# Graph stage laid out anew (neighbour product ahead of the attention, scores on block-diagonal operands filled by DMA), key rows in eight 256 KB transfers

## The diff under test

The score products no longer take 32x32 blocks: the differences are kept by head, four transfers of each batch copy the rows of each quarter of the partitions into a zeroed buffer (`apart`), and one matmul over 128 rows makes four quarters' scores. The linear map is applied to the differences first (`values`), from two fp16 parts of a scaled weight, ACT keeps the products, and the attention is one fp32 product per column and quarter, which DVE reads with the scale. The transposes of the differences, the two fp16 halves of the weights and the separate output product are gone. The softmax and the block transpose of the short last batch run on its own slots only. Centre features come by DMA from the normalised input. The key rows come one method at a time. The order on TensorE is scores, attention of two steps ago, values; in a run's first step attention, values, scores.

```diff
-def load_rows(sp, d, w, s, b, n):
+def load_rows(sp, d, w, s, b, n, m):
     sem = (s.rows0, s.rows1)[n % 2]
-    sp.dma_start(w.row_hi[:, n % 2], bcast_rows(d.keys_hi, b)).then_inc(sem, 16)
-    sp.dma_start(w.row_lo[:, n % 2], bcast_rows(d.keys_lo, b)).then_inc(sem, 16)
+    sp.dma_start(w.row_hi[:, n % 2, m], bcast_row(d.keys_hi, b, m)).then_inc(sem, 16)
+    sp.dma_start(w.row_lo[:, n % 2, m], bcast_row(d.keys_lo, b, m)).then_inc(sem, 16)
...
+            def set_apart(q):
+                sp.wait_ge(s.x16, q + 1)
+                if q >= 2:
+                    sp.wait_ge(s.scored, q - 1)
+                for c in range(NCH):
+                    rows = slice(HD * c, HD * (c + 1))
+                    sp.dma_start(w.apart[rows, q % 2, c, :], flat(w.x16[rows, q % 2])).then_inc(apart(q), 16)
...
+            for step in range(steps):
+                r, k, done, last = at_step(step)
+                if step < NQ:
+                    set_apart(step)
+                if k < METHODS and r in (1, 2):
+                    j = NS + r - 1
                     sp.wait_ge(s.ranked, METHODS * NCH * (j - 1))
-                load_rows(sp, d, w, s, (it * (NS * PAIRS) + NS + j) & (LAT - 1), j)
+                    load_rows(sp, d, w, s, (it * (NS * PAIRS) + NS + j) & (LAT - 1), j, k)
...
-            def low_half(q):
...
-            def keep_mixed(q, h):
...
+            def keep_values(q, n):
...
+                act.copy(w.values[:, q % 2, us[0] * cols:(us[-1] + 1) * cols],
+                         g.ps[:, 4 + i % 2, 0:len(us) * cols]).then_inc(s.vkept, 1)
...
             for step in range(steps):
                 r, k, done, last = at_step(step)
-                high_half(step - 1)
-                keep_mixed(step - 2, 0)
...
                 put_in_place(step - 1)
-                if not last:
-                    keep_mixed(step - 2, 1)
+                for n in range(2):
+                    keep_values(step, n)
                 if step < NQ:
                     act.wait_ge(s.shifted, step + 1)
...
+                for n in range(2, 4):
+                    keep_values(step, n)
...
-                pe.matmul(g.ps[:, 0, :], g.swap[:, :], w.raw[:, :], start=True, stop=True).then_inc(s.swapped, 1)
+                for h in range(HEADS):
+                    if h == 2:
+                        pe.wait_ge(s.centre, made(r))
+                    for c in range(NCH):
+                        ins = pe.matmul(g.ps[HD * c:HD * (c + 1), h // 2, (h % 2) * F_COLS:(h % 2 + 1) * F_COLS],
+                                        g.pick[:, h, :], w.raw[:, P * c:P * c + F_COLS], start=True, stop=True,
+                                        skip_group_check=True)
...
-            def turn(q):
...
+            def scores(q):
...
+                for u in range(nu):
+                    bank, at = base + u // 4, u % 4 * P
+                    for h in range(HEADS):
+                        ins = pe.matmul(g.ps[HD * h:HD * (h + 1), bank, at:at + P], w.x16[:, q % 2, h, u, :],
+                                        custom(w.apart[:, q % 2], (h * U_MAX + u) * HD,
+                                               [[HEADS * U_MAX * HD, NCH], [1, HD]]),
+                                        start=False, stop=(u % 4 == 3 or u == nu - 1), skip_group_check=True)
...
+            def values(q):
...
+                    for u in us:
+                        at = (u - us[0]) * cols
+                        for part in range(2):
+                            for h in range(HEADS):
+                                ins = pe.matmul(g.ps[HD * h:HD * (h + 1), 4 + i % 2, at:at + cols],
+                                                w.x16[:, q % 2, h, u, :], w.wnei[l][:, part, h, :], start=(part == 0),
+                                                stop=(part == 1), skip_group_check=True)
...
-            def outputs(q):
+            def attention(q):
...
+                if q:
+                    pe.wait_ge(s.taken, q)
+                for u in range(BATCH_U[q % NB]):
+                    for c in range(NCH):
+                        row, at = c * o % P, c * o // P * 256 + u * HD
+                        slot = u * NCH + c
+                        ins = pe.matmul(g.ps[row:row + o, 6, at:at + HD],
+                                        w.values[:, q % 2, slot * o:(slot + 1) * o],
+                                        w.fullT[:, q % 2, HD * slot:HD * (slot + 1)], start=True, stop=True,
+                                        skip_group_check=True)
...
-                attention(step - 2, 0)
                 if step < NQ:
-                    turn(step)
-                    scores(step)
+                    if k == 0:
+                        attention(step - 2)
+                        values(step)
+                        scores(step)
+                    else:
+                        scores(step)
+                        attention(step - 2)
+                        values(step)
+                else:
+                    attention(step - 2)
...
-                dve.transpose(w.fullT[:, q % 2, :], flat(w.full[:, q % 2]).bitcast(F32)).then_inc(s.attn, 1)
+                dve.transpose(w.fullT[:, q % 2, 0:HD * slots(q)], w.full[:, q % 2, 0:HD * slots(q)]).then_inc(s.attn, 1)
...
-                keep_outputs(step - 3)
+                keep_outputs(step - 2)
```

More of the change, by code:

```diff
@@ L40 @@
 F_LEFT = KNN // 2
-F_COLS = F_LEFT + DIM + 8
+F_COLS = P + KNN
+C_COLS = P + 2
+RAW_COLS = F_LEFT + DIM + F_LEFT
 TAIL = KNN // 2 - 1
@@ L326, in graph_weights @@
     with ExitStack() as st:
[L327 to L334, removed]
+        s = semaphores(nc, st, "gw", "loaded step zeroed multiplied largest turned range spread")
+        scratch, rows = flat(w.values), flat(w.row_hi)
+        lin = [scratch[0:64, 1024 * l:1024 * (l + 1)] for l in range(2)]
+        conv = [scratch[0:64, 2048 + P * l:2048 + P * (l + 1)] for l in range(2)]
+        bias = [scratch[0:64, 2304 + l:2305 + l] for l in range(2)]
+        size = [HEADS * NCH * o for o in OUTS]
+        cf = [rows[:, 1024 * l:1024 * l + size[l]] for l in range(2)]
+        nf = [rows[:, 2048 + 1024 * l:2048 + 1024 * l + size[l]] for l in range(2)]
+        zeroed = (w.x16, w.apart, w.raw, w.sorted, w.centre, w.centre16, w.full)
         with nc.Block() as block:
@@ L347, in _ @@
             def _(pool):
-                for t in zeroed[3:]:
+                for t in zeroed[2:]:
                     pool.memset(flat(t), 0.0).then_inc(s.zeroed, 1)
@@ L353, in _ @@
             def _(pe):
-                pe.wait_ge(s.loaded, 16 * 9)
+                pe.wait_ge(s.loaded, 16 * 10)
                 for l in range(2):
[L356 to L359, removed]
+                    for n in range(2 * HEADS):
+                        pe.matmul(g.ps[:, l, n * OUTS[l]:(n + 1) * OUTS[l]], lin[l][:, P * n:P * (n + 1)],
+                                  conv[l][:, 0:OUTS[l]], start=True, stop=True)
+                    ins = pe.matmul(g.ps[:, 2 + l, 0:1], conv[l], bias[l], start=True, stop=True)
                 ins.then_inc(s.multiplied, 1)
+                for l in range(2):
+                    pe.wait_ge(s.largest, l + 1)
+                    pe.transpose(g.ps[0:1, 4, 0:P], w.scale[:, l:l + 1], g.ident[:, :]).then_inc(s.turned, 1)
+                    pe.wait_ge(s.range, l + 1)
+                    pe.matmul(g.ps[:, 5, 0:1], w.ones[:, :], w.top[:, :], start=True, stop=True).then_inc(s.spread, 1)
             @block.vector
@@ L364, in _ @@
                 link = chain(dve, s.step)
-                for t in zeroed[0:3]:
+                for t in zeroed[0:2]:
                     dve.memset(flat(t), 0.0).then_inc(s.zeroed, 1)
@@ L368, in _ @@
                 dve.wait_ge(s.zeroed, len(zeroed))
+                link(dve.memset(w.ones[:, :], 1.0))
                 for l in range(2):
[L370 to L376, removed]
+                    o, products = OUTS[l], [g.ps[:, l, half * HEADS * OUTS[l]:] for half in range(2)]
+                    link(dve.tensor_copy(w.bias[:, l:l + 1], g.ps[:, 2 + l, 0:1]))
+                    for product, whole in zip(products, (cf[l], nf[l])):
+                        link(dve.tensor_tensor(custom(whole, 0, [[NCH * o, HEADS], [o, NCH], [1, o]]),
+                                               custom(product, 0, [[o, HEADS], [0, NCH], [1, o]]),
+                                               custom(w.quarters[:, :], 0, [[0, HEADS], [1, NCH], [0, o]]), ALU.mult))
+                    whole, parts = cf[l], w.wcen[l]
                     for p in range(3):
@@ L422, in _ @@
                 for x in range(NS):
-                    load_rows(sp, d, w, s, x, x)
+                    for m in range(METHODS):
+                        load_rows(sp, d, w, s, x, x, m)
             @block.vector
@@ L442, in graph_layers @@
         release(nc, s)
-        s = semaphores(nc, st, "graph", "gathered centred raw swapped sorted x16 turned xT scored packed shifted exped normed high low placed attn part "
```

(151 more changed lines are left out.)

259 lines of the change are left out of this document (102 added, 157 removed).

## The program it belongs to

```python
def _get_graph_features(feats, inds_list, perm, W_lin, b_lin, k=K):
    ...
    for inds in inds_list:
        neigh = gather(feats, inds)
        gf = jnp.concatenate([jnp.broadcast_to(center, (B, N, k, C)), neigh - center], axis=-1)
        per_method.append(gf)
    ...
    x16 = x.astype(jnp.float16).astype(jnp.float32)
    qh = x16.reshape(B * N, k, nheads, headdim)          # headdim 32
    scores = jnp.einsum('bihd,bjhd->bhij', qh, qh) / np.float32(np.sqrt(headdim))
    attn = jax.nn.softmax(scores, axis=-1)
    out = jnp.einsum('bhij,bjhd->bihd', attn, qh).reshape(B * N, k, total)
    fused = out @ W_lin.T + b_lin
```

## Baseline

| quantity | value |
|---|---|
| device time, median of 3 | 4370.47 us (4367.32 to 4372.9) |
| the profiled execution | 4372.17 us |
| span of its profile | 4370.4 us |
| PE, DVE, ACT, POOL busy over the span | 75%, 64%, 53%, 25% |
| DMA moved | 99.88 MB |

### Profiler output for the unedited kernel

How to read it: one execution, slowest core, us unless ns; L and a number is a source line. 1 busy time by engine, 2 the same in 40 slices (tenths; PEclk the granted TensorE clock), 3 DMA queues, 4 the chain that set the end, 5 groups by cost and what they waited for, 6 DMA issues and landing times. The chain is left out here.

```text
span 4370.4 us, 132890 instructions
## 1 busy us (share of the span) xinstructions
PE 3270.2 (75%) x58640; PEld 1915.1 (44%) x58640; DVE 2792.8 (64%) x5345; ACT 2324.9 (53%) x3825; POOL 1099.6 (25%) x1561
## 2 busy tenths in 40 slices
PE   0177776776767777677775698998998998998855
PEld 0144443444444444444443333554554554554343
DVE  6578876788767887678776383654555555553052
ACT  0375664757647676475663123665665665663020
POOL 0233332333323232233330221222222322321000
PEclk6556666566665766667666899999999999998856
DMA  0200001000010000100000211000000000001100
GB/s 18 85 23 4 24 3 43 23 3 24 4 43 22 10 17 3 43 23 21 6 4 13 83 48 40 22 12 12 22 12 12 22 12 12 22 12 40 49 0 25
DMA packets 27689, 99.88 MB, mean 23 GB/s; under 512 B 7979, under 2 KB 9520, under 8 KB 18775
## 3 DMA queue, kind: packets, MB, share of 16 engines
q1 hardware_dynamic: 27094, 91.12, 5.9%
HBM read 86.55 MB, written 4.55 MB: 21 GB/s over the span
## 5 line engine op out<-in xcount | busy, mean ns | idle before, releaser
L1787 DVE RECIPROCAL at_R<-at_R 128x512 f32<-128x512 f32 x128 | 429.2, 3353 | 319.6 <-ACT at_R L1741 319.6
L578 POOL TENSOR_TENSOR a_x<-a_sorted,a_centre 128x240 f16<-128x240 f32 (+1 forms) x768 | 444.1, 608 | 386.7 <-ACT a_sorted L633 306.7
L809 PE MATMUL ps<-a_fullT,a_xT 32*32 32x64 f16 x22016 | 343.8, 223 | 243.5 <-DVE a_fullT L940 142.4
L643 ACT COPY a_att<-ps 128x512 f32<-128x512 f32 (+1 forms) x704 | 369.9, 578 | 253.0 <-PE ps L809 250.6
L828 PE MATMUL ps<-a_att,a_wnei 128*64 128x256 f32 (+3 forms) x3072 | 416.9, 522 | 67.3 <-ACT a_att L643 27.3
L1626 POOL TENSOR_SCALAR at_pr<-at_pr,at_sum 128x544 f32<-128x544 f32 x128 | 210.4, 1644 | 921.5 <-DVE at_sum L1809 921.5
L656 ACT ACTIVATE a_full<-a_pair,g_own 128x640 f16<-128x640 f16 x576 | 438.3, 837 | 2.6 <-POOL a_pair L601 2.6
L809 PEld LDWEIGHTS ps<-a_fullT,a_xT 32*32 32x32 f16 x22016 | 235.3, 107 | 443.6 <-issue 194.8
L919 DVE TENSOR_REDUCE a_e<-ps 128x320 f32<-128x960 f32 x192 | 221.3, 1153 | 286.4 <-PE ps L786 286.2
L601 POOL TENSOR_TENSOR a_pair<-a_e,a_pair 128x320 f16<-128x320 f32 x192 | 172.5, 898 | 862.7 <-ACT a_pair L664 862.7
L786 PEld LDWEIGHTS ps<-a_x 32*32 32x32 f16 x22016 | 203.0, 95 | 188.0 <-issue 181.9
(11 more groups left out here) (421 smaller groups left out, 7046.5 us busy)
## 6 DMA issues: line engine op xcount, KB each, us to landing
a_row_hi<-scratch_keys_hi SPq DMA_DIRECT2D x18, 1024.0 KB, 4.7
a_row_lo<-scratch_keys_lo SPq DMA_DIRECT2D x18, 1024.0 KB, 6.8
g_xn<-in_ctxT SPq DMA_DIRECT2D x17, 1024.0 KB, 4.9
pl_wq<-in_wq SPq DMA_DIRECT2D x8, 1024.0 KB, 6.5
po_wo<-in_wo SPq DMA_DIRECT2D x8, 1024.0 KB, 4.8
e_wb<-in_e_wb SPq DMA_DIRECT2D x2, 1024.0 KB
ca_wk<-in_wk SPq DMA_DIRECT2D x1, 2048.0 KB, 15.2
ca_wv<-in_wv SPq DMA_DIRECT2D x1, 2048.0 KB, 19.4
```

The source lines that it names most:

```text
L578: ins = pool.tensor_tensor(custom(w.x16[:, q % 2], HD * c, [[4 * HD, nu], [KNN, 3], [1, KNN]]), custom(w.sorted[:, r % 2], P * c + at, [[3 ...
L643: ins = act.copy(custom(w.att[:, q % 2], 2 * (2 * bank * U_MAX + us[0]) * HD, [[2 * U_MAX * HD, 2], [1, 2 * len(us) * HD]]), custom(g.ps[: ...
L809: ins = pe.matmul(g.ps[HD * a:HD * (a + 1), 4 + c % 2, at:at + 2 * HD], w.xT[rows, q % 3, u, HD * a:HD * (a + 1)], weights[rows, 2 * HD * ...
L1787: link(dve.reciprocal(t.R[:, j % 2, :], t.R[:, j % 2, :]))
```

## Measured

Change in run time: +0.68%.

The kernel takes 4402.28 us against 4371.68 us before it: slower, ratio 1.0068, 95% interval [1.0054, 1.0081], some 30 us. The prediction was 4260 us.

The account below looks back on a forecast made before the run. The prediction took DVE, the busiest engine in the graph loop, and the waits it feels as the bound; 80 + 50 + 30 - 48 = 112 us saved from 4370 gave 4258, stated as 4260 us, range 4080 to 4440.

Parts of the forecast that it names:

- short last batch of each run: On DVE: 3 columns of 8 no longer cost full transpose, reduction and softmax; about 2.5 us in each of 32 runs, 80 us saved.
- the wait for the output product: On DVE: about 50 of 62 us of waiting should go, since that product now runs early in its step.
- scores issued first: On TensorE: should save some 30 us of DVE's score wait outside the boundaries.
- Smaller key transfers are hidden either way: Key row loads: the smaller transfers were claimed to be hidden, with no time booked for them.
- the hop at the boundaries: Transfer into the block-diagonal buffer between last difference and first score: about 1.5 us more, 32 times, 48 us added.
- The rival that did not come: TensorE in layer 1: 2.5 us more in 86 full batches, 215 us against 112, 4470 us; slower had chance 0.27.

## Looking back

### Why the prediction was wrong

The prediction was 112 us faster; the kernel is 30 us slower. The main cause of the measured outcome is that the first scores of each of the 32 runs (a run is one row in one graph layer, six batches) wait longer, mostly behind the DMA copies that now stand between the differences and the score products. DVE's waits there rose from 240 to 432 us, which swallowed the 192 us that DVE gained elsewhere (84 of work, 62 of waits for the output product, 46 of waits for scores inside runs). With 26 us more of weight preparation ahead of the loop, 30 us are left over. The experiments show the copies' part: another order of issue at the start of a trip gave back 39 us, and leaving out the copies of each run's first batch gave a further 72, so 111 us hang on the copies and on what is queued ahead of them.

**What DVE gains was right in sum, not term by term.** The prediction booked 80 us for the short last batch of each run, 50 for the wait for the output product and 30 for scores issued first, 160 in sum. The short batch is worth 2.2 us a run by the rows, 71 in all, and putting it back over all slots cost 56 us, so 80 was too much. The product wait fell by 62 us, and no wait for scores is left inside a run, 46 us. Not booked: DVE's other work got cheaper too. The rank count fell from 811 to 757 ns and the placing from 455 to 348 ns, while the new form of the output addition rose from 378 to 435. The traces show these sizes; which part of the change made the first two shorter was not tried.

**The step that failed first: "Smaller key transfers are hidden either way."** The prediction put nothing on the queue at the start of a trip. There the block-diagonal copies of the first batch stand on the same queue behind 16 key and 12 feature transfers. The differences were ready at 772.3 us and their copies were issued at 788.2. From the last difference operations to the first score reduction the four trip starts took 4.3 us before and 22.2 after, on average: 71 us in all, where the 1.5 us that the prediction put on each boundary make 6. With only the eight transfers of the first key row left ahead and the rest spread behind, the kernel took 4359.75 us, ratio 0.9978 [0.9967, 0.9988]: the sign of the result turns on the order of issue alone, 39 us. Undoing the split into 256 KB alone gave 20 us, moving the features alone 18. The split is only one part of it: the prediction asked when the key rows are needed and not what is queued behind them.

The Trainium skill, "DMA: Bandwidth & Descriptors", section "Queues, rings and completion order", says that each DMA engine takes the descriptors of a queue in order. The traces agree: with the feature transfers moved away, a copy issued right behind 4 MB of key rows needed 9.9 us to the reduction that waits for it, 6.0 at a boundary inside a trip, with no key rows just ahead.

**The term that was mis-sized: 48 us for the hop at the boundaries.** The prediction put 1.5 us on each of 32 boundaries for the transfer into the block-diagonal buffer. At the 28 boundaries inside trips, the ordinary ones, the time from the last difference operations to the reduction grew by 2.6 us on average, 72 us; with the 71 of the trip starts that is 143 us, not 48. Leaving out the copies of each run's first batch, on the kernel with the new order of issue, gave 72 us (ratio 0.9813), and the score waits fell by 71: time and idle time went one to one. Of the 4.3 us from issue to the mask product that opens the score sums, value products cover 1.7 in a layer 0 run and 3.7 in a layer 1 run; the four copies are issued one after another, 2.76 us for four at a trip start.

The waits at the 28 ordinary boundaries grew by more than the hop, 117 us, 4.2 each. Another 35 us of it is DVE being done earlier than before, measured against the gather of the next run's features, and only behind the 12 layer 1 runs: there it now waits 9.9 us on average, 3.4 before. The remaining 10 lie between that gather, once ACT keeps it, and the last difference. The prediction took its 4.7 us from a boundary between two layer 0 runs, where DVE's wait grew least.

The Trainium skill, "DMA: Bandwidth & Descriptors", section "Rules for kernel authors", advises to coalesce small transfers, those under 64 KB being mostly overhead. These copies are 64 KB each, just at that bound, with a median of 2.0 us from issue to landing here; four merged into one were not tried, so no run here shows what that would give.

**A step that was missing: the preparation.** Scale, reciprocal and two parts of the weights form a serial chain, and the first key row is asked for at 170.85 us instead of 147.77. With the later landing it is 26 us, read from the two traces and not tried by a run.

**The rival that did not come.** It was feared that TensorE would bind in layer 1, with 5.2 us of weight loads for a batch. DVE never waits for scores inside a run, and a train of 64 such loads took between 1.95 and 3.5 us. TensorE's own waits ahead of the attention are for DVE, 437 us:

```profile
L854 PE MATMUL ps<-a_fullT,a_values 128*32 128x32 f32 (+1 forms) x11008 | 332.0, 245 | 440.1 <-DVE a_h L980 437.0
```

Only at the start of a layer 1 run does its order of work show: the value products, 3.6 us there, stand ahead of the first scores. In the kernel without the first copies the time from the last difference operations to the reduction stays at 5.6 us in these 16 runs, 3.9 before, which is 27 us; in layer 0 runs it is back at what it was.

**What stays open.** The reordering and the missing copies give back 111 us, the kernel then standing at 4289 us. Some 85 of the 192 us of waits are left. By the trace of that kernel 33 of them are DVE coming early to the gather behind layer 1 runs, 27 the value products ahead of a layer 1 run's first scores, 11 the way from the kept gather to the last difference, and 14 lie at trip starts and in the batches behind them. These are readings of traces: of the early DVE, putting the short batch back showed a part (21 us less wait behind layer 1 runs). Another place on TensorE for the gather, which stands behind the attention and the value products, was not tried, and neither were scores ahead of the value products in a run's first step.

### What to carry to other kernels

When a change puts a transfer between two engines, look at what its queue holds at that moment: everything issued ahead is on the path, by number of issues and by bytes, even if nobody needs it for a long time. A pipeline that refills at every run or trip pays such a hop once per refill, here 2.6 us at an ordinary boundary and 17.9 at the start of a trip. Work saved inside a run counts only as far as the chain through the refill ends earlier too: of the 71 us of the short batch 12 came back as idle time of DVE. Sum the waits by place, inside runs and at each kind of boundary, before pricing either; one boundary is not all of them.

### What the runs showed of the hardware

TensorE's granted clock rose although TensorE was busy less. From 215 to 2380 us of the kernel before and of the changed one (stretch, its us, busy us of PE, PEld, DVE, ACT and POOL with instructions, PEclk, DMA share, GB/s):

```profile
215.00:2380.00 2165.00, 1572.48 (x51039) 981.51 (x51036) 1663.07 (x3658) 1359.79 (x2301) 662.00 (x1181) 0.65 0.05 18
215.00:2380.00 2165.00, 1245.94 (x31712) 947.71 (x31888) 1570.52 (x3637) 867.91 (x1754) 509.71 (x1006) 0.74 0.16 42
```

PE is busy 58% of the stretch at a mean of 0.74 of full speed; before, it was busy 73% at 0.65. The two levels are 1.2 and 2.4 GHz, and the mean lies between them in both. What differs on TensorE is that it runs fewer and larger products, score products over 128 rows instead of 32x32 blocks; which of the differences moved the clock was not tried.
